# A twelve-layer graph network on one core: expert chunks of 128 slots, second matrices in SBUF addressed by register, rows turned ahead, relations fused with the stage before

### What is the reference?

```python
# ffn0 and ffn2: 8 experts, each node goes to 2 of them (D = 256, H = 512)
h = gelu(x @ W1[e] + b1[e]); y = h @ W2[e] + b2[e]
x = x + share0 * y0 + share1 * y1
# relations, after ffn0: 16 matrices mixed from 8 bases
W = einsum('rb,bio->rio', w_comp, weight)
table[n, r, :] = layernorm(x)[n] @ W[r]      # gathered by the edges that follow
# ffn1: 8 experts with a capacity (H = 1024), each node goes to 1 of them
y = (relu(x @ w1[e] + b1[e]) @ w2[e] + b2[e]) * gate, limited; x = x + y
```

### What does the change do?

1. `experts_by_chunk` takes chunks of 128 slots, 56 of them (7168 slots; before 8192). The second matrices and b2 of all 8 experts are loaded into SBUF once (`AllWeights.begin`, issued by SP in the `gates` stage); PE and DVE pick an expert's part by a register, 14 registers being loaded at a time. `w1s` is still loaded per chunk. The loop over chunks is written out. PE turns rows two chunks ahead; the four blocks of hidden values share one PSUM bank, two banks in turn. POOL gathers 5 chunks ahead and scatters chunk c - 3. The mixing parts lie after chunks 0, 2, 4, 6 of each 7, and its bases lie in `m.XN`.
2. `relations` of ffn0 takes over the adding and the norm: loads of `made_rows` by groups, adds and norm of a group among the tiles' copies on DVE, PE's stream without a stop between groups.
3. `SlotSource` makes its arrays in parts of 5 tiles; the product is taken the other way round, and then copied and transposed.
4. `experts_with_room`: the weights of experts 0 and 1 are issued in `gates`; PE turns the rows of expert e + 1 between `first(e)` and `second(e)`; DVE adds b2 in place of the 1-row matmuls (one instruction more per row tile); 3 output banks.

```diff
-    YB = 2; B = 4; RT = room // P                       (experts_by_chunk)
...
+    RB, CR, AR, OB, WB = 5, 3, 3, 5, 4
+    GROUP = chunks // 4
...
+            for c in range(chunks):                     (SP)
+                e = sp.value_load(m.EXPERT[0:1, c:c + 1], min_val=0, max_val=EX - 1)
+                if c >= WB:
+                    sp.wait_ge(hid_in, c - WB + 1)
+                sp.dma_start(w1s[:, c % WB, :, :], weights.w1[bass.ds(e, 1)].rearrange("a (k p) h -> p (a k) h", p=P)).then_inc(w1_in[c % WB], 16)
+                if mixing and c == WB - 1:
+                    mixing.load(sp)
...
+            def second(c):                              (PE)
+                pe.wait_ge(act_in, c + 1)
+                if c >= 2:
+                    pe.wait_ge(outs_in, c - 1)
+                for k in range(MB):
+                    w = weights.w2[:, bass.ds(expert[c], 1), k, :].rearrange("p a d -> p (a d)")
+                    ins = nc.tensor.matmul(out[:, c % 2, 0:D], act[:, c % AR, k, :], w, start=(k == 0), stop=(k == MB - 1))
...
+            for c in range(chunks):
+                if c and c % GROUP == 0:
+                    expert += experts_of(pe, registers[c // GROUP % 2], c // GROUP)
+                first(c)
+                if c + 2 < chunks:
+                    turn(c + 2)
+                if c:
+                    second(c - 1)
...
+            add_group(0)                                (relations, DVE)
+            normed.statistics(v, me, 0)
+            add_group(1)
+            normed.rows(v, me, 0)
+            normed.statistics(v, me, 1)
+            normed.rows(v, me, 1)
+            for t in range(NT):
...
+            for e in range(count):                      (experts_with_room, PE)
+                first(e)
+                if e + 1 < count:
+                    turn(e + 1)
+                second(e)
...
-        with ExitStack() as routing:                    (moe_layer)
...
+            weights = AllWeights(nc, m, weighing, name + "_weights", a[prefix + "W1"], a[prefix + "W2"], a[prefix + "b2"])
...
-                norm(nc, m, "n1", m.X)
-                relations(nc, m, "rel", related)
```

More of the change, by code:

```diff
@@ L1285, in gates, with _ @@
         asks = [0]
+        if weights is not None:
+            @block.sync
+            def _(sp):
+                weights.begin(sp)
         @block.gpsimd
@@ L1492, in _ @@
         @block.vector
         def _(v):
[L1494 to L1503, removed]
+            me = Own(v, own)
@@ L1505, in _, with columns @@
         @block.scalar
         def _(a):
[L1507 to L1520, removed]
+            def columns(t):
+                a.wait_ge(turned_in, t + 1)
+                if t >= 2:
+                    a.wait_ge(total_in, (t - 1) * PAIRS)
+                nc.scalar.copy(cols[:, t % 2, :, :].rearrange("p k n -> p (k n)"), turned[:, t % 2, 0:KD * P]).then_inc(cols_in, 1)
@@ L1539, in product @@
                     for k in range(KD):
[L1540 removed]
+                        ins = nc.tensor.matmul(total[:, j % BANKS, :], cols[:, t % 2, k, :],
                                                w[:, k, 2 * j:2 * j + 2, :].rearrange("p r d -> p (r d)"), start=(k == 0), stop=(k == KD - 1))
                     ins.then_inc(total_in, 1)
[L1544 to L1553, removed]
+            turn(0)
@@ L1720, in _ @@
         def _(sp):
[L1721 to L1729, removed]
+            for e in range(B, count):
+                sp.wait_ge(done, e - B + 1)
+                weights.load(sp, e)
         @block.gpsimd
@@ new lines, in second @@
+            def second(e):
+                pe.wait_ge(act_in, (e + 1) * MB)
+                for j in range(RT):
+                    n = e * RT + j
+                    if n >= YB:
+                        pe.wait_ge(out_taken, n - YB + 1)
+                    for k in range(MB):
+                        ins = nc.tensor.matmul(out[:, n % YB, 0:D], act[:, e % B, k, j * P:(j + 1) * P], weights.w2[:, e % B, k, :],
+                                               start=(k == 0), stop=(k == MB - 1))
+                    ins.then_inc(out_in, 1)
@@ L1795, in _ @@
+            columns(0)
+            for e in range(count):
+                if e >= B:
+                    a.wait_ge(out_in, (e - B + 1) * RT)
+                for mb in range(MB):
+                    n = e * MB + mb
+                    a.wait_ge(hid_in, n + 1)
+                    nc.scalar.activation(act[:, e % B, mb, :], hid[:, n % HB, 0:room], ACT.Relu, bias=m.B1[:, n:n + 1]).then_inc(act_in, 1)
+                if e + 1 < count:
+                    columns(e + 1)
         @block.vector
@@ new lines, in _, with turn @@
+            registers = [[pe.alloc_register(f"{name}_pe{g}_{j}") for j in range(GROUP)] for g in range(2)]
+            expert = []
+            def turn(c):
+                pe.wait_ge(rows_in[c % RB], 16 * (c // RB + 1))
+                if c >= 2:
+                    pe.wait_ge(cols_in, c - 1)
+                for k in range(KD):
+                    ins = nc.tensor.transpose(turned[:, c % 2, k * P:(k + 1) * P], rows[:, c % RB, k * P:(k + 1) * P], m.ident[:, :])
+                ins.then_inc(turned_in, 1)
@@ new lines, in first @@
+            def first(c):
+                pe.wait_ge(cols_in, c + 1)
+                if c >= 2:
+                    pe.wait_ge(act_in, c - 1)
+                pe.wait_ge(w1_in[c % WB], 16 * (c // WB + 1))
+                for mb in range(MB):
+                    for k in range(KD):
+                        ins = nc.tensor.matmul(hid[:, c % 2, mb * P:(mb + 1) * P], w1s[:, c % WB, k, mb * P:(mb + 1) * P], cols[:, c % CR, k, :], start=(k == 0), stop=(k == KD - 1))
+                ins.then_inc(hid_in, 1)
@@ L2808, in _ @@
+            turn(0)
+            turn(1)
+            weights.wait(pe)
+            for c in range(chunks):
+                if c and c % GROUP == 0:
[5 more added lines that the diff above has]
+                    second(c - 1)
+            second(chunks - 1)
         @block.scalar
         def _(a):
-            a.sem_inc(act_in, HB - 1)
@@ L2855, in _ @@
-            made(0, None)
-            with v.Fori(0, chunks // B - 1) as i:
-                if mixing:
-                    me.loop(i, B * mixing.STEPS)
-                made(i + 1, i)
+            weights.wait(v)
+            for c in range(chunks):
+                if c % GROUP == 0:
+                    expert = experts_of(v, registers, c // GROUP)
+                if c >= OB:
+                    v.wait_ge(stored[c % OB], 16 * (c // OB))
+                v.wait_ge(out_in, c + 1)
+                v.tensor_tensor(outs[:, c % OB, :], out[:, c % 2, 0:D], weights.b2[:, bass.ds(expert[c % GROUP], 1), :].rearrange("p a d -> p (a d)"),
+                                ALU.add).then_inc(outs_in, 1)
+                if mixing:
+                    if c == 0:
+                        mixing.wait(v)
+                    if c % 7 in (0, 2, 4, 6):
+                        part = c // 7 * 4 + c % 7 // 2
+                        mixing.part(v, me, part // 2, part % 2)
```

522 lines of the change are left out of this document (272 added, 250 removed).

### What does the profiler show before the change?

The page is one execution under the profiler, slowest core; times in us unless marked ns, Lnnn a source line. Parts: engine busy times, 40 slices in busy tenths (PEclk is TensorE's granted clock), DMA queues, the critical chain, the costliest instruction groups (busy, mean ns, idle before and its releaser), DMA issues. The chain is left out here.

```text
span 6012.6 us, 80730 instructions
## 1 busy us (share of the span) xinstructions
PE 4577.7 (76%) x21891; PEld 3239.4 (54%) x21891; DVE 3345.4 (56%) x11028; ACT 1944.9 (32%) x6770; POOL 2969.4 (49%) x3099
## 2 busy tenths in 40 slices
PE   1978887888397898777498698848859885888568
PEld 0646655565276343444255477637747773677335
DVE  8877776666545323555533566660156665576632
ACT  1941111110132111000111366633336663566422
POOL 2777774776343002777121477604347761777200
PEclk9988998999598898877699677769967776677679
DMA  1024443444165233333222344406544452444200
GB/s 36 16 66 118 119 116 98 119 118 110 61 201 184 111 141 136 105 105 105 55 86 74 118 131 133 117 23 211 173 125 133 131 124 76 131 134 132 63 10 21
DMA packets 309887, 641.16 MB, mean 107 GB/s; under 512 B 62855, under 2 KB 187550, under 8 KB 306334
## 3 DMA queue, kind: packets, MB, share of 16 engines
q0 software_dynamic: 141536, 372.26, 23.0%
q1 hardware_dynamic: 160126, 256.89, 12.4%
q10 hardware_dynamic: 7872, 7.87, 0.4%
HBM read 515.49 MB, written 121.29 MB: 106 GB/s over the span
## 5 line engine op out<-in xcount | busy, mean ns | idle before, releaser
L2090 POOL DMA_INDIRECT gat_edges_got<-wide_table,gat_edges_index x1248 | 1202.9, 964 | 658.6 <-issue 374.1
L2315 ACT ACTIVATE gat_edges_got<-gat_edges_got 128x64 f32<-128x64 f32 x4056 | 976.7, 334 | 0.1
L2361 PE MATMUL gat_edges_agg<-gat_edges_got,XN 128*128 128x260 f32 x2496 | 945.1, 529 | 13.1 <-ACT gat_edges_got L2315 9.6
L796 POOL DMA_INDIRECT sage_edges_got<-rows_table,sage_edges_index x832 | 792.1, 952 | 324.3 <-issue 250.9
L2223 DVE TENSOR_TENSOR AGG<-AGG,gat_edges_agg 128x260 f32 x1248 | 522.5, 419 | 446.4 <-PE gat_edges_agg L2361 432.4
L2361 PEld LDWEIGHTS gat_edges_agg<-gat_edges_got,XN 128*128 128x128 f32 x2496 | 610.2, 264 | 147.0 <-ACT gat_edges_got L2315 24.3
L851 PE MATMUL sage_edges_agg<-sage_edges_got,sage_edges_hot 128*128 128x260 f32 x1664 | 534.9, 432 | 176.5 <-DVE sage_edges_hot L812 99.7
L796 POOL DMA_INDIRECT rel_edges_got<-related_table,rel_edges_index x416 | 395.0, 950 | 552.2 <-SPq L74 425.6
L2339 PEld LDWEIGHTS gat_edges_maxima<-gat_edges_tops,XN 128*128 128x128 f32 x2496 | 455.3, 268 | 93.6 <-DVE gat_edges_tops L2121 72.9
L2339 PE MATMUL gat_edges_maxima<-gat_edges_tops,XN 128*128 128x4 f32 x2496 | 434.3, 302 | 35.4 <-DVE gat_edges_tops L2121 35.3
L851 PEld LDWEIGHTS sage_edges_agg<-sage_edges_got,sage_edges_hot 128*128 128x128 f32 x1664 | 286.4, 204 | 304.9 <-DVE sage_edges_hot L812 194.8
(11 more groups left out here) (485 smaller groups left out, 7451.0 us busy)
## 6 DMA issues: line engine op xcount, KB each, us to landing
related_table<-rel_outs SPq DMA_DIRECT2D x25, 2048.0 KB, 6.3
gat_edges_cold<-cold_hot SPq DMA_DIRECT2D x78, 512.0 KB
ffn_experts_w1s<-in_L_ffn_W_dram SPq DMA_DIRECT2D x64, 512.0 KB
ffn_experts_w2s<-in_L_ffn_W_dram SPq DMA_DIRECT2D x64, 512.0 KB
gat_edges_got<-wide_table,gat_edges_index POOLq DMA_INDIRECT x1248
sage_edges_got<-rows_table,sage_edges_index POOLq DMA_INDIRECT x832, 2.8
cold_hot<-sage_edges_sort_flat SPq DMA_DIRECT2D x104, 128.0 KB
wide_table<-AGG SPq DMA_DIRECT2D x15, 650.0 KB, 3.4
```

What stands on the lines that cost most here:

```text
L796: gp.indirect_dma_start(out=got[:, r, 0:D], out_offset=None, in_=table, in_offset=bass.IndirectOffsetOnAxis(ap=index[:, r:r + 1], axis=0)) ...
L2090: gp.indirect_dma_start(out=got[:, k, :], out_offset=None, in_=table, in_offset=bass.IndirectOffsetOnAxis(ap=index[:, k:k + 1], axis=0)).t ...
L2315: ins = nc.scalar.activation(features, features, ACT.Copy, scale=rows_of(b, k)[:, h * HW + HC:(h + 1) * HW])
L2361: nc.tensor.matmul(agg[:, c % BANKS, 0:TW], hot[:, c % RING, :], rows_of(b, k), start=True, stop=True).then_inc(summed, 1)
```

### What were the times without the change?

| | |
|---|---|
| median of 3 runs | 6007.62 us (6006.86 to 6013.72) |
| profiled execution, its own time | 6014.67 us |
| its span (first to last instruction) | 6012.6 us, so 2.1 us lie around it |
| mean granted TensorE clock | 0.814 |
| PE busy | 4577.7 us (76%) |
| DVE busy | 3345.4 us (56%) |
| POOL busy | 2969.4 us (49%) |
| ACT busy | 1944.9 us (32%) |

### What did the forecast say?

PE was taken to bound the experts and relations. The terms -60.9 - 54.7 - 42 - 48.3 - 15 + 6 = -214.9 us take the profiled 6014.67 to 5799.8; with the median 7.05 lower, 5793 us, range 5755 to 5830.

### Faster or slower?

Faster: a run takes 3.7% less time than it did.

The changed kernel takes 5782.92 us (median of 4 runs, 5775.12 to 5789.23), the kernel before 6007.24 in the same comparison: a ratio of 0.9626, 95% interval 0.961 to 0.9643. The forecast was 5793, with a range of 5755 to 5830.

| stage | before, us | after, us | change | forecast |
|---|---|---|---|---|
| gates of ffn0, ffn1, ffn2 | 9.60, 6.96, 7.47 | 10.92, 8.27, 10.40 | +5.6 | +6 |
| places of ffn0, ffn1, ffn2 | 45.48, 28.84, 45.46 | 34.01, 21.71, 34.01 | -30.1 | -15 |
| experts of ffn0 | 295.06 | 235.19 | -59.9 | -60.9 |
| experts of ffn2 | 289.27 | 236.70 | -52.6 | -54.7 |
| adding, norm and relations | 419.51 | 384.14 | -35.4 | -42 |

A forecast was written before the change was run, and what follows sets the result against it.

The forecast's parts named there:

- Hidden matmuls of 128 columns at 112 ns: Experts of ffn0 and ffn2: 16 hidden instructions a chunk at 112 ns each, 1.79 us (bounds 1.73 and 1.95).
- Spacing by the load's record (203 ns): Rival, chunk experts: narrow matmuls spaced by their weight loads, chunk 1.46 us longer, +163 us, 5956 in all; chance 0.10.
- the 179 ns: Chunk experts: 128-column matmul spacing estimated from the skill page instead of 112 ns, +120 us, 5913 in all.
- Register-addressed outputs at no cost: Chunk experts: the register behind each output matmul priced at nothing, 8 outputs at 216 ns, 1.73 us a chunk.
- Experts of ffn0: ffn0's expert stage: 8 + 2 + 215.6 + 2 + 6.8 = 234.4 us against 295.3, -60.9.
- DMA as a rival: Rival, chunk experts: transfers limited to 189 or 175 GB/s set the chunks, +35 to +72 us, 5828 to 5865; chance 0.13.
- Relations: Adding, norm and relations: first product after 18.4 us, -34, and four boundaries of 2.0 us gone, -8.
- a first row, its transposes and ACT's copy 2.3: Start of relations: last term, 2.3 us, of the 18.4 us before the first relation product.
- The lumps of norm: Relations: lumps of norm on DVE could cost up to 3 x 4 us; none taken, for PE's bank slack.
- Places: Places stages: PE starts some 6 us earlier, copy and transpose add 1.2; -5 for each of three, -15.
- the bound that I gave for a rising clock: Places: bound of -30 us if PE's clock rises in the product, beside the forecast -15.
- ffn1 and gates: ffn1's experts -48.3 us, an expert in 28.6; gates 0, +5 and +1, +6, for weight loads issued there.

The follow-up runs named there:

- the one without ffn1's extra gathers: Changed kernel with ACT's first copy before the second group's root, weight loads begun in places, 16 extra gathers each in ffn0 and ffn2: 5764.19 us, 0.9588 of before.
- the changed kernel's other trace: The changed kernel itself, nothing changed, run again as the measure beside a follow-up version: 5780.01 us, 0.9622 of the kernel before.

### Why was the prediction right?

The total, 10 us from the forecast, owes something to luck: the places gave 15 us more than forecast, relations and the experts 11 less.

- **Hidden matmuls of 128 columns at 112 ns:** 111 to 112. Spacing by the load's record (203 ns) doesn't occur. Nor do the 179 ns that were estimated from the Trainium skill, "TensorE: Matmul & The Clock Gate", Back-to-back issue gap; this kernel's rows decide. That the trace of before has no such product is a misreading. A sorting step in its graph layers has 832 of them, fp32 and with new weights each, two in turn with two of 2 columns. A round of four takes 404.30 - 403.85 = 0.45 us, 112 ns apiece, and would have put the rival lower:

```profile
403.85 0.47 PE L614 MATMUL sage_edges_sort_colds<-sage_edges_sort_perm,sage_edges_hot 128*128 128x128 f32 x2
...
404.30 0.47 PE L614 MATMUL sage_edges_sort_colds<-sage_edges_sort_perm,sage_edges_hot 128*128 128x128 f32 x2
```

- **Register-addressed outputs at no cost:** 216 ns, as before; of the four register loads two show as stops, 1.15 and 1.13 us, 2.3 in all.
- **Experts of ffn0:** 234.4 forecast, 235.2 measured, by two errors that cancel. Chunks took 3.735 and not 3.85 (-6.4 us: there were no waits to add), and the end 13.3 and not 6.8 (+6.5: POOL's drain, which I had taken over from a stage with another number of transfers).
- **DMA as a rival** was priced wrongly. It took 189 GB/s for what the queues can do; that was what the kernel asked for, as the share of 0.58, named against it, said. 347 were to be had, so the rival deserved less than its 0.13.
- **Relations:** -42 forecast, -35.4 measured. The first product came after 22.2 us, not 18.4. The terms of that sum add up to 20.1: the 1.65 us of the five tiles' statistics were not added. The step "a first row, its transposes and ACT's copy 2.3" failed besides: ACT's order puts the second group's root ahead of that copy. The version with the two exchanged (the one without ffn1's extra gathers) has the first product 19.7 us after its stage's start, 1865.16 - 1845.42. The lumps of norm, which I had priced at nothing, cost 2.7 us.
- **Places:** -15 forecast, -30.1 measured, the bound that I gave for a rising clock. The arrays in parts gave 15.1 us over the three stages, as forecast; the product with its operands exchanged, which the sum had at no gain, gave the other 15.0.
- **ffn1 and gates:** an expert takes 28.6 us, as forecast. The gates' sum, +5.6 (+6), is right by luck: 0, +5 and +1 were forecast for ffn0, ffn1 and ffn2, and +1.3, +1.3 and +2.9 came. In the changed kernel's other trace they are +0.6, +1.4 and +2.6.

### What carries over to other kernels?

Halving the tile of a loop doubles its boundaries: it lost 18 us here as a change by itself (6.9 of them at POOL's end), and paid only with the loop written out and the waits within a tile gone. A transfer rate read from a window is a demand while the DMA share is well under 1.00: 189 to 198 GB/s at 0.57 to 0.61 here, and 347 at 1.00. When two matmul operands can change places, measure both orders and read the granted clock of each: here it was 0.50 with 56 moving columns and 0.77 with 128.

### What did the runs show of the hardware that was not expected?

TensorE ran 100 back-to-back matmul instructions with 56 moving columns at 1.2 GHz to the end (21.55 us, granted clock 0.50). With the operands exchanged, 128 columns moving, it rose from 1.2 to 2.4 GHz within the same products (0.77 over 13 us). And POOL's drain at a stage's end came to 82 ns for each indirect transfer in the stage, up to 9.20 us for 112, and was 2.1 to 2.3 for 128 in the pair layers: 16 more gathers on an engine that is not the bound shortened ffn0's stage by 7 us.
